# Text stage of an early-fusion block: zero-filled tile rows, a 64-column product, and weight loads issued in the image stage

### Which function is being tuned?

```python
x = emb[tokens] + _pos_encoding(L, D, emb.dtype)          # (32, 77, 192)
q = heads(x @ wq + bq); k = heads(x @ wk + bk); v = heads(x @ wv + bv)
scores = jnp.einsum('bhqd,bhkd->bhqk', q, k) / jnp.sqrt(jnp.asarray(dh, x.dtype))
weights = jax.nn.softmax(scores, axis=-1)
attn = jnp.einsum('bhqk,bhkd->bhqd', weights, v)
attn = attn.transpose(0, 2, 1, 3).reshape(B, L, D)
h1 = _layer_norm(x + attn @ wo + bo, gamma1, beta1)
ff = jax.nn.relu(h1 @ w1 + b1) @ w2 + b2
return _layer_norm(h1 + ff, gamma2, beta2)
```

### What was edited?

The tiles that TensorE transposes or multiplies in the text stage now have 128 partitions, and VectorE writes zeros to partitions 64 to 127 once at the start (the data then overwrites partitions 64 to 76). Transposes read 96 partitions and move 96 columns of the identity; the columns past 77 are overwritten by the next transpose or not read. The product of probabilities and values contracts over 128 partitions, and for each head moves 64 columns of values, the head's own 16 and the 48 behind them; the next heads overwrite those 48. The nine weight loads are issued from the image stage, behind the loads of its last step, so their tiles live across both stages.

```diff
@@ new function
+def load_text_weights(sp, T, C):
+    tx, loaded = C["tx"], C["tx_loaded"]
+    sp.dma_start(tx["wqk"][:, :, :, :], T["wqk"]).then_inc(loaded, 16)
+    for name in ("wv", "wo", "w1"):
+        sp.dma_start(tx[name][:, :, :], T[name]).then_inc(loaded, 16)
+    sp.dma_start(tx["bqk"][:, :], T["bqk"]).then_inc(loaded, 16)
+    sp.dma_start(tx["b1"][:, :], T["b1"]).then_inc(loaded, 16)
+    sp.dma_start(tx["w2"][:, :, :], T["w2"].rearrange("(k p) d -> p k d", p=128)).then_inc(loaded, 16)
+    sp.dma_start(tx["rows"][:, :, :].rearrange("p r d -> p (r d)"),
+                 T["rows"][0, 0:8 * D].partition_broadcast(NTXT)).then_inc(loaded, 16)
+    sp.dma_start(tx["pos"][:, :], T["pos"]).then_inc(loaded, 16)
@@ image_phase, SyncE
                     load(it + 1)
+                    if it == STEPS - 2:
+                        load_text_weights(sp, T, C)
                     store(it)
@@ text_phase, tiles
-        xg = m.sb("xg", [NTXT, TG, D])
+        xg_all = m.sb("xg", [128, TG, D])
+        xg = xg_all[0:NTXT, :, :]
-        v = m.sb("v", [NTXT, TG, D])
+        v_all = m.sb("v", [128, TG * D + 3 * DH])
+        v = v_all[0:NTXT, 0:TG * D].rearrange("p (b d) -> p b d", b=TG)
-        e = m.sb("e", [NTXT, 2, 4, U, NTXT])
+        e_all = m.sb("e", [128, 2, 4, U, NTXT])
+        e = e_all[0:NTXT, :, :, :, :]
-        pT = m.sb("pT", [NTXT, 2, 4, U * NTXT])
+        pT_all = m.sb("pT", [128, 2, 4, U * NTXT])
+        pT = pT_all[0:NTXT, :, :, :]
...
@@ text_phase, SyncE: the nine loads leave this place
-                for t, name in ((wqk, "wqk"), (wv, "wv"), (wo, "wo"), (w1, "w1")):
...
@@ text_phase, TensorE: turn (xg_all, attn_all and h1_all in place of xg, attn and h1)
-                            last = pe.transpose(ps[0:K, first + k, b * NTXT:(b + 1) * NTXT], src[:, b, 128 * k:128 * k + K],
-                                                ident[0:NTXT, 0:NTXT])
+                            last = pe.transpose(ps[0:K, first + k, b * NTXT:b * NTXT + 96], src[0:96, b, 128 * k:128 * k + K],
+                                                ident[0:96, 0:96])
@@ text_phase, TensorE: attention
-                                last = pe.transpose(ps[0:NTXT, 4 - 4 * un + j, c * NTXT:(c + 1) * NTXT], e[:, un, j, c, :],
-                                                    ident[0:NTXT, 0:NTXT])
+                                last = pe.transpose(ps[0:NTXT, 4 - 4 * un + j, c * NTXT:c * NTXT + 96], e_all[0:96, un, j, c, :],
+                                                    ident[0:96, 0:96])
...
-                                last = pe.matmul(ps[0:NTXT, 4 - 4 * un, b * D + h * DH:b * D + (h + 1) * DH],
-                                                 pT[:, un, h % 4, c:c + NTXT], v[:, 2 * un + b, h * DH:(h + 1) * DH],
+                                at = (2 * un + b) * D + h * DH
+                                last = pe.matmul(ps[0:NTXT, 4 - 4 * un, b * D + h * DH:b * D + (h + 4) * DH],
+                                                 pT_all[:, un, h % 4, c:c + NTXT], v_all[:, at:at + 4 * DH],
                                                  start=True, stop=True, skip_group_check=True)
@@ text_phase, VectorE
-                chain(ve.memset(C["ymax_txt"][:, :], 0.0))
+                ve.memset(C["ymax_txt"][:, :], 0.0)
+                chain(ve.memset(xg_all[64:128, :, :], 0.0))
...
                 embed(0)
+                ve.memset(v_all[64:128, 0:TG * D], 0.0)
+                ve.memset(v_all[:, TG * D:], 0.0)
+                ve.memset(e_all[64:128, :, :, :, :], 0.0)
+                ve.memset(attn_all[64:128, :, :], 0.0)
+                ve.memset(h1_all[64:128, :, :], 0.0)
+                chain(ve.memset(pT_all[64:128, :, :, :], 0.0))
                 scores(0)
```

More of the change, by code:

```diff
@@ L141, in pool_copy @@
     return pool.tensor_tensor(out, src, one.to_broadcast(list(src.shape)), ALU.mult)
+TEXT_LOADS = 9
+def load_text_weights(sp, T, C):
[9 more added lines that the diff above has]
+    sp.dma_start(tx["pos"][:, :], T["pos"]).then_inc(loaded, 16)
 def image_phase(nc, T, C):
@@ L408, in text_phase @@
         m = Mem(nc, ctx, "tx")
[L409 to L416, removed]
+        wqk, bqk, wv, wo, w1, b1, w2, rows, pos = (C["tx"][k] for k in ("wqk", "bqk", "wv", "wo", "w1", "b1", "w2", "rows", "pos"))
+        w_loaded = C["tx_loaded"]
         bv, bo, gam1, bet1, b2, gam2, bet2 = (rows[:, i, :] for i in range(1, 8))
-        pos = m.sb("pos", [NTXT, D])
-        xg = m.sb("xg", [NTXT, TG, D])
+        xg_all = m.sb("xg", [128, TG, D])
+        xg = xg_all[0:NTXT, :, :]
         xbo = m.sb("xbo", [NTXT, TG, D])
@@ L425, in text_phase @@
         kT = m.sb("kT", [128, 4, 3, W])
-        v = m.sb("v", [NTXT, TG, D])
+        v_all = m.sb("v", [128, TG * D + 3 * DH])
+        v = v_all[0:NTXT, 0:TG * D].rearrange("p (b d) -> p b d", b=TG)
         mx = m.sb("mx", [NTXT, 2, 4, U])
-        e = m.sb("e", [NTXT, 2, 4, U, NTXT])
+        e_all = m.sb("e", [128, 2, 4, U, NTXT])
+        e = e_all[0:NTXT, :, :, :, :]
         zs = m.sb("zs", [NTXT, 2, 4, U])
         rz = m.sb("rz", [NTXT, 2, 4, U])
-        pT = m.sb("pT", [NTXT, 2, 4, U * NTXT])
-        attn = m.sb("attn", [NTXT, TG, D])
+        pT_all = m.sb("pT", [128, 2, 4, U * NTXT])
+        pT = pT_all[0:NTXT, :, :, :]
+        attn_all = m.sb("attn", [128, TG, D])
+        attn = attn_all[0:NTXT, :, :]
         aT = m.sb("aT", [128, 2, W])
@@ L441, in text_phase @@
         h1n = m.sb("h1n", [NTXT, TG, D])
-        h1 = m.sb("h1", [NTXT, TG, D])
+        h1_all = m.sb("h1", [128, TG, D])
+        h1 = h1_all[0:NTXT, :, :]
         h1T = m.sb("h1T", [128, 2, W])
@@ L449, in text_phase @@
         ps = m.ps("ps", [128, 8, 512])
-        w_loaded = m.sem("w_loaded")
         kT_zeroed = m.sem("kT_zeroed")
@@ L484, in text_phase @@
         vchain = m.sem("vchain")
-        NLOAD = 9
+        NLOAD = TEXT_LOADS
         with nc.Block() as block:
@@ L636, in turn_hidden @@
                     pe.wait_ge(h1_ready, g + 1)
-                    turn(h1, 0, h1_turned)
+                    turn(h1_all, 0, h1_turned)
                 def hidden(g, base, first):
@@ L654, in turn_x @@
                     pe.wait_ge(x_ready, n + 1)
-                    turn(xg, 2, x_turned)
+                    turn(xg_all, 2, x_turned)
                 def qkv(n, base, first):
@@ L703, in attention @@
                     pe.wait_ge(attn_ready, n * 2 + 2)
-                    turn(attn, 2, a_turned)
+                    turn(attn_all, 2, a_turned)
                     pe.wait_ge(aT_ready, n + 1)
@@ L2567, in program @@
         C["ocls"] = m.sb("ocls", [128, 2, NCLS, B])
+        C["tx_loaded"] = m.sem("tx_loaded")
         with ExitStack() as first:
+            text_sb = lambda name, shape: first.enter_context(nc.sbuf_tensor(f"c_tx_{name}", shape, F32))
+            C["tx"] = {"wqk": text_sb("wqk", [128, 2, 2, 384]), "bqk": text_sb("bqk", [128, 6]),
+                       "wv": text_sb("wv", [128, 2, D]), "wo": text_sb("wo", [128, 2, D]),
+                       "w1": text_sb("w1", [128, 2, F]), "b1": text_sb("b1", [128, FT]),
+                       "w2": text_sb("w2", [128, FT, D]), "rows": text_sb("rows", [NTXT, 8, D]),
+                       "pos": text_sb("pos", [NTXT, D])}
             C["idx"] = first.enter_context(nc.sbuf_tensor("c_idx", [NTXT, B], I32))
```

### Where does the old version spend its time?

One profiled execution on the slowest core, in us unless ns is written; L12 is line 12 of the kernel. 1 busy time (PEld: TensorE's weight loads), 2 busy tenths in 40 slices (PEclk: granted clock), 3 DMA queues, 4 the chain that ended last, 5 costly groups with the idle time before them and its releaser, 6 DMA issues. The chain is left out here.

```text
span 2018.5 us, 35900 instructions
## 1 busy us (share of the span) xinstructions
PE 1479.7 (73%) x10613; PEld 1118.9 (55%) x10613; DVE 1424.5 (71%) x3125; ACT 1247.2 (62%) x3008; POOL 451.5 (22%) x1032
## 2 busy tenths in 40 slices
PE   6888388888888862867444444435999968999968
PEld 6888377777777752655111111113555547888857
DVE  5677344655556645967999999988888966788840
ACT  2655233323323314868999999985999956777741
POOL 6111100000000000011333333324666720111100
PEclk9888678987888975989555555557999979999976
DMA  7667200000000002346011111102333352222210
GB/s 184 192 180 190 103 1 1 9 9 9 0 9 9 9 10 71 89 172 235 26 33 35 39 35 33 33 17 71 104 97 104 95 183 79 77 77 76 68 27 3
DMA packets 88255, 140.99 MB, mean 70 GB/s; under 512 B 12456, under 2 KB 69755, under 8 KB 88065
## 3 DMA queue, kind: packets, MB, share of 16 engines
q1 hardware_dynamic: 86049, 137.99, 23.5%
q0 software_dynamic: 1536, 1.90, 0.4%
q10 hardware_dynamic: 608, 0.31, 0.1%
HBM read 94.36 MB, written 45.80 MB: 69 GB/s over the span
## 5 line engine op out<-in xcount | busy, mean ns | idle before, releaser
L1331 PE MATMUL rw_ps<-rw_qk 32*128 32x273 bf16 x768 | 138.1, 404 | 230.6 <-DVE rw_sums L1366 139.0
L1400 ACT ACTIVATE rw_ps<-rw_ps,rw_nb 128x273 f32<-128x273 f32 x608 | 290.5, 523 | 15.4 <-POOL rw_nb L1298 14.1
L1359 DVE TENSOR_REDUCE rw_nm<-rw_ps 128x2 f32<-128x546 f32 x448 | 292.3, 697 | 10.8 <-PE rw_ps L1331 10.8
L1691 ACT ACTIVATE pr_e<-pr_ps 128x819 f32<-128x819 f32 x288 | 233.9, 854 | 32.9 <-PE pr_ps L1635 25.2
L1331 PEld LDWEIGHTS rw_ps<-rw_qk 32*128 32x128 bf16 x768 | 39.6, 100 | 329.0 <-DVE rw_sums L1366 154.1
L1767 DVE TENSOR_SCALAR pr_p<-pr_e 128x822 bf16<-128x822 f32 x288 | 176.0, 650 | 25.9 <-ACT pr_e L1691 13.8
L1400 ACT ACTIVATION_READ_ACCUMULATOR rw_ps<-rw_ps,rw_nb 128x1 f32 x608 | 164.0, 270 | 0.0
L325 PE MATMUL im_psx<-im_weff,im_xt 120*128 120x193 f32 x784 | 145.4, 351 | 21.9 <-DMA im_xt<-in_xcol 21.1
L1635 PE MATMUL pr_ps<-pr_q,raw_tiles 128*128 128x273 bf16 x864 | 151.6, 285 | 11.7 <-DMA pr_q<-kept_QK 11.3
L325 PEld LDWEIGHTS im_psx<-im_weff,im_xt 120*128 120x128 f32 x784 | 143.3, 208 | 22.7 <-DMA im_xt<-in_xcol 21.6
L1298 POOL TENSOR_TENSOR rw_nb<-rw_nm,c_sc 128x2 f32<-128x2 f32 x448 | 86.1, 194 | 268.4 <-DVE rw_nm L1359 268.4
(11 more groups left out here) (373 smaller groups left out, 3650.1 us busy)
## 6 DMA issues: line engine op xcount, KB each, us to landing
im_xt<-in_xcol SPq DMA_DIRECT2D x49, 480.0 KB, 10.5
kept_QK<-qk_qko SPq DMA_DIRECT2D x32, 411.0 KB, 2.8
rw_qk<-kept_QK SPq DMA_DIRECT2D x32, 411.0 KB
raw_tiles<-kept_QK SPq DMA_DIRECT2D x128, 51.4 KB, 1.8
pr_q<-kept_QK SPq DMA_DIRECT2D x32, 205.5 KB, 2.5
qz_yt<-kept_Y SPq DMA_DIRECT2D x32, 204.8 KB
out_hin<-kept_H SPq DMA_DIRECT2D x26, 252.0 KB, 3.2
out<-out_out SPq DMA_DIRECT2D x26, 252.0 KB
```

The lines of the kernel that those rows point to most:

```text
L1331: ins = pe.matmul(ps[:, bank + c, 0:N], qk[r, s, 0, g, t * 128:(t + 1) * 128], qk[r, s, 1, g, 0:N], start=True, stop=True)
L1359: v.tensor_reduce(nm[:, s, columns(pair)], ps[:, bank:bank + w, 0:N], AX.X, ALU.max, negate=True).then_inc(maxed, 1)
L1400: ins = act.activation(scores, scores, ACT.Exp, bias=nb[:, s, i:i + 1], scale=alpha, accum_out=zz[s][:, i:i + 1])
L1691: act.activation(e[:, w % 3, :, 0:N], ps[:, 3 * at:3 * at + 3, 0:N], ACT.Exp, scale=alpha).then_inc(exp_done[at], 1)
```

### What were the times without the change?

| what | value |
|---|---|
| time, median of 3 runs (lowest to highest) | 2021.09 us (2020.76 to 2023.55) |
| profiled execution: its time, its span | 2020.63 us, 2018.5 us |
| busy share of the span: TensorE, VectorE, ScalarE, GpSimd | 73%, 71%, 62%, 22% |
| 440 to 500 us (text): TensorE, VectorE, ScalarE busy | 52.88, 34.00, 19.34 us |
| granted clock, whole span / 0 to 230 us (image) / 440 to 500 us | 0.796 / 0.89 / 0.83 |
| granted clock, 440 to 446 us, while the scores run | 1.00 |

### What was predicted before the run?

In later batches VectorE's normalizations were to set when the scores begin, and at the start ScalarE's wait for the zero fills limited the gain. Sum: 2021 - 46 (eight groups) - 10 (early loads) = 1965 us, range 1946 to 1992.

### Did it help?

The kernel now needs 2.9% less time.

The changed kernel takes 1965.54 us, the median of four runs (1955.29 to 1967.14), against 2020.92 us for the kernel before, measured beside it: a ratio of 0.9712, 95% interval 0.9678 to 0.9747, faster by 55 us. The profiled execution took 1966.95 us, with a span of 1965.2 us. The forecast was 1965 us.

The account below looks back on a forecast made before the run.

Parts of the forecast that it names:

- The product becomes nearly what the scores are and holds the clock: Text stage, TensorE's product of probabilities and values: 10.52 to 6.83 us in each of eight groups.
- The low level then leaves the output projection too: Text stage, TensorE's output projection behind the product: 5.40 to 2.76 us in each group, 21.1 us in all.
- Wider transposes cost 0.9 us a group: Text stage, TensorE's transposes: 24 of 77 columns take 1.82 us, at 96 columns 2.27 us; 0.9 us more for 48.
- Net 46 us from the eight groups: Text stage: 5.7 us gained in each group after the wider transposes' cost, 46 us over eight groups.
- Later batches gain little: Text stage, later batches: little gain, since VectorE's normalizations then set when the scores begin; no size given.
- Early loads give 10 us, and the fills hide: Text stage start: early weights end VectorE's 12.07 us wait, giving 10 us; new fills should hide behind the first projections.
- The limit named in the forecast: Text stage start: ScalarE still waits for the zero fills, which end at about 234.6 us; the early loads give 10 us.
- The strongest way to slower: Eight groups: 64 columns don't hold the clock, product 3.1 us and transposes 0.9 us more; 2043 us; slower's chance 0.06.

Follow-up runs that it names:

- experiment 1: The changed kernel with the product of probabilities and values moving 16 columns again, still over 128 rows: 2001.38 us, ratio 0.9907 against the kernel before.

### Why the forecast came out right, and which of its terms was mis-sized

The main cause is the clock of TensorE during the product of probabilities and values. With 16 columns for each head the engine was busy without a gap, yet the granted clock fell to 0.53, and 96 instructions took 9.7 to 12.6 us. With 64 columns they take 6.79 us at 1.00. Putting the 16 columns back alone, with zero rows, wide transposes and early loads kept, cost 36 us: 2001.4 us instead of 1965.5 us.

The forecast said, step by step:

- *The product becomes nearly what the scores are and holds the clock: 10.52 to 6.83 us.* Right. Over eight groups the products went from 84.5 to 54.3 us, 30.1 us less, where 29.5 us were forecast (8 x 3.69). The forecast named 128 rows and 64 columns together; it is the columns that do it, since over 77 rows the product still takes 6.79 us (with wide transposes in all eight groups, with narrow ones in seven), and over 128 rows with 16 columns it takes 7.67 to 10.52 us. At the full clock 64 columns cost no more than 16: in 2.00 us TensorE has 32 instructions of the product with either, and with 80. Weight loads are under way in 2.00 of these 2.00 us; that they set the pace was not shown, since no run changed the number of weight columns.
- *The low level then leaves the output projection too: 5.40 to 2.76 us in each group, 21.1 us in all.* This is the mis-sized term. In the kernel before, the granted clock was 0.50 over the whole of the projection in the earlier trace rows, from 475.30 to 480.70 us, and 1.00 in the 16 matmuls for the values behind it (488.84 to 491.40 us). The projections went from 40.1 to 31.0 us, 9.1 us less. In five of eight groups they still take 4.50 us, since the clock now falls after the two pauses around the transposes of the attention rows (0.71 and 0.82 us idle). With those pauses filled by matmuls of no use, the projection takes 2.83 us in every group and the kernel 1952.8 us, 13 us less by the medians (the intervals overlap slightly), 8.4 us of it in the projections; with 80 columns instead of 64 nothing changes (4.50 us in five groups). The forecast also took the low stretch of one group for all: before, the projections took 4.50 to 5.41 us. Of the 12 us missing, the five slow projections are 8.4 us and this is 3.1 us.
- *Wider transposes cost 0.9 us a group, 7.2 us.* The transposes of the exponentials went from 32.2 to 37.3 us, 5.1 us more. The forecast booked them as a cost alone. With narrow ones and the product over 77 rows the kernel took 1974.2 us; with wide ones and the same product 1966.6 us (the intervals overlap slightly). In the first group the wide ones bring the clock back after the pause for the exponentials (from 0.50 to 1.00), and the narrow ones don't (0.50 to the end of the product): the product behind them then took 12.66 us instead of 6.79 us.
- *Net 46 us from the eight groups.* This is eight times 5.7 us: 3.69 us from the product and 2.64 us from the output projection by the earlier trace rows, and 0.3 us from the transposes of the attention rows, which was my estimate and came to 0.4 us, less 0.9 us. Measured 41.1 us. Product, projection, attention transposes (10.3 to 7.0 us) and wide transposes make 37 us of it. Another 2.5 us are shorter waits for VectorE ahead of the second batch of transposes, 3.8 us in all before and 1.3 us after, and 1.7 us are the hidden layers (60.3 to 58.6 us).
- *Later batches gain little.* Right: TensorE's waits for VectorE's values ahead of the scores add up to 11.4 us both before and after.
- *Early loads give 10 us, and the fills hide.* Right: the first scores begin 10.9 us earlier, and issuing the loads late again cost 12 us by the medians (1977.8 us, intervals touching), 9.2 us of it at the first scores. The limit named in the forecast, GpSimd's zero fills ahead of ScalarE, is the wait that now ends last there (3.20 us).

So the sum hit 1965 us with one term 12 us too large, and so close a hit is luck. The other terms and the shorter waits that were not counted gave about 8 us more than forecast, and the last few us are below what the four runs differ by (12 us).

The strongest way to slower, a clock that stays low at 64 columns with the product at 13.7 us, did not come for the whole stage; the 12.66 us of the first group with narrow transposes and a product over 77 rows show that it was a real one.

### What carries over to other kernels?

A TensorE batch that is busy without a gap may still run at half its clock: read the granted clock beside the length of the batch (0.50 over 3.50 of 3.50 us in experiment 1), and compare batches with the same number of instructions (96 here: scores 6.83 us, product 10.52 us before). Moving more columns can be free, as from 16 to 80 here at the full clock (32 instructions in 2.00 us), and here it was what kept the clock. After that, look for short pauses between batches, since here the next loss stood behind them (4.50 us for the projection instead of 2.83 us).

### What did the runs show of the hardware that was not expected?

- The clock fell with no idle time of TensorE at all: in the product of 16 columns over 128 rows TensorE is busy 2.54 of 2.54 us at 1.00 and then 4.00 of 4.00 us at 0.54, in the middle of the batch and with no pause in it.
- Holding the clock and bringing it back are different things. The product of 64 columns over 77 rows held 1.00 in seven groups and, begun at 0.50, stayed there for 12.66 us. The narrow transposes of that group didn't bring it back either (0.50 while busy 3.00 of 3.00 us); in the kernel after it came back during the wide ones (0.64 over their last 3.5 us, 1.00 behind them). Whether their rows or their columns do it was not tried, nor whether a product over 128 rows would have brought it back behind narrow transposes. The scores, 77 columns over 128 rows, do bring it back: in one group of the kernel after it was 0.50 from 358 to 360 us, in the midst of them, and 1.00 from 362 us to their end.
- Pauses of 0.71 and 0.82 us with eight transposes between them were enough to drop the clock in five of eight groups (a mean of 0.60 to 0.61 over their projections, 1.00 over the other three). Why it spares the others is open.
